# A recommendation tower: nine of 26 tables looked up by products instead of eleven, and 68 gathers instead of 62

## The edit

Unit 5 goes: tables 0 and 2 are gathered for tiles 1 to 3 too, so every tile has 17 gathers (68 in all). The first table keeps plain float32 products for its first four chunks; its second half is split into high and low like the others, and arrives after the second table. Subtractions are done in two halves, between one-hot columns. The ids' rows come from DRAM as 128 written-out copies instead of one row read 128 times. Six one-hot buffers of VectorE replace five. Layer 2 of tile 1 goes ahead of `grams(2)`; the last group of tile 3 goes ahead of one half of layer 2 of tile 2.

```diff
-UNITS = [((1, 8), 0), ((9, 10), 0), ((18, 19), 0), ((20, 22), 0), ((25,), 0),
-         ((0, 2), 1)]
+UNITS = [((1, 8), 0), ((9, 10), 0), ((18, 19), 0), ((20, 22), 0), ((25,), 0)]
-CHUNKS = [8, 8, 8, 8, 8, 10]
+CHUNKS = [8, 8, 8, 8, 8]
-RAWS, TABLE_RING, RING_DVE = 3, 4, 5
+SPLITS = [1, 0] + list(range(2, TABLES))
+RAWS, TABLE_RING, RING_DVE = 3, 4, 6
+HALF = CHUNKS[0] // 2 * 128
...
-                sizes = [4, 4, 4, 2, 1]
+                sizes = [4, 4, 4, 4, 1]
...
-            eng.dma_start(id_rows[u][:, :], bass.AP(onehot_ids.tensor, sum(size[:u]), [[0, P], [1, size[u]]])
-                          ).then_inc(id_rows_loaded[u], 16)
+            eng.dma_start(id_rows[u][:, :], onehot_ids[:, sum(size[:u]):sum(size[:u + 1])]).then_inc(id_rows_loaded[u], 16)
...
-            load_table(0)
+            sp.dma_start(whole[:, 0:HALF], first_rows[:, 0:HALF]).then_inc(table_loaded[0], 16)
             load_table(1)
+            sp.dma_start(whole[:, HALF:], first_rows[:, HALF:]).then_inc(rest_loaded, 16)
+            load_table(2)
             load_id_rows(sp, 1)
-            load_table(2)
...
-                        if k == 0:
+                        if k == 0 and c < CHUNKS[0] // 2:
...
                             mm = pe.matmul(to, whole[:, c * DIM:(c + 1) * DIM], hot.bitcast(F32)[:, i * width:(i + 1) * width],
-                                           start=(c == 0), stop=(c == CHUNKS[u] - 1))
+                                           start=(c == 0), stop=False)
+                            continue
...
             grams(0)
-            look_up(5, range(CHUNKS[5]))
             fold(0)
...
+            layer_2(1, 0)
 
             grams(2)
-            layer_2(1, 0)
             layer_2(1, 1)
...
             layer_2(2, 0)
+            turn_groups(3, range(4, GROUPS[3]))
             layer_2(2, 1)
-            turn_groups(3, range(4, GROUPS[3]))
...
+            def rest_of_table(k, half):
+                n, source = SPLITS.index(k), table_rows(k)
+                width = source.shape[1] // 2
+                cols = slice(width * half, width * (half + 1))
...
+                rest = dve.tensor_tensor(table_lo[(k - 1) % TABLE_RING][:, cols], source[:, cols], upper[n % 2][:, cols],
+                                         ALU.subtract)
+                if half == 1:
+                    rest.then_inc(lo_ready, 1)
...
+            def unit_and_tables(u, a, b):
+                make_hot(u, range(0, 2))
+                mask_table(a)
+                rest_of_table(a, 0)
+                make_hot(u, range(2, 3))
+                rest_of_table(a, 1)
+                make_hot(u, range(3, 5))
+                mask_table(b)
+                rest_of_table(b, 0)
+                make_hot(u, range(5, 6))
+                rest_of_table(b, 1)
+                make_hot(u, range(6, 7))
...
-            load_id_rows(act, 0)
             act.activation(touched[:, :], ones[:, 0:1], ACT.Abs)
```

More of the change, by code:

```diff
@@ L90, in dlrm_tower @@
         raw = [sb(f"raw{i}", [P, in_ring(RAWS, i)]) for i in range(RAWS)]
-        upper = [sb(f"upper{i}", [P, in_ring(2, i)]) for i in range(2)]
+        upper = [sb(f"upper{i}", [P, max(chunks_of[k] for k in SPLITS[i::2]) * DIM]) for i in range(2)]
         table_hi = [sb(f"table_hi{i}", [P, in_ring(TABLE_RING, i)], F32R) for i in range(TABLE_RING)]
@@ L163, in dlrm_tower, with table_rows @@
         moves_of = [2 if u == FRONT - 1 else 1 for u in range(len(UNITS))]
+        def table_rows(k):
+            return whole[:, HALF:] if k == 0 else raw[(k - 1) % RAWS][:, 0:chunks_of[k] * DIM]
         def looked_up_bank(u):
@@ L206, in load_table @@
                 rows = tables[LOOKED_UP[k]].rearrange("(p c) d -> p (c d)", c=chunks_of[k])
-                if k == 0:
[L208 to L211, removed]
                 if k > RAWS:
-                    sp.wait_ge(lo_ready, k - RAWS)
+                    sp.wait_ge(lo_ready, SPLITS.index(k - RAWS) + 1)
                 sp.dma_start(raw[(k - 1) % RAWS][:, 0:chunks_of[k] * DIM], rows).then_inc(table_loaded[k], 16)
+            first_rows = tables[LOOKED_UP[0]].rearrange("(p c) d -> p (c d)", c=chunks_of[0])
             sp.dma_start(ids_sb[:, :, :], ids_tiles).then_inc(ids_loaded, 16)
-            load_table(0)
+            sp.dma_start(whole[:, 0:HALF], first_rows[:, 0:HALF]).then_inc(table_loaded[0], 16)
             load_table(1)
+            sp.dma_start(whole[:, HALF:], first_rows[:, HALF:]).then_inc(rest_loaded, 16)
+            load_table(2)
             load_id_rows(sp, 1)
-            load_table(2)
             load_table(3)
@@ L288, in look_up @@
                             pe.wait_ge(embedded, sum(moves_of[:u]))
[L289 to L296, removed]
-                            mm = pe.matmul(to, whole[:, c * DIM:(c + 1) * DIM], hot.bitcast(F32)[:, i * width:(i + 1) * width],
-                                           start=(c == 0), stop=(c == CHUNKS[u] - 1))
[L299 to L304, removed]
+                        if k == 0 and c < CHUNKS[0] // 2:
+                            if c == 0:
+                                pe.wait_ge(table_loaded[0], 16)
+                            mm = pe.matmul(to, whole[:, c * DIM:(c + 1) * DIM], hot.bitcast(F32)[:, i * width:(i + 1) * width],
+                                           start=(c == 0), stop=False)
+                            continue
+                        begin = 0 if k > 0 else CHUNKS[0] // 2
+                        if c == begin:
+                            pe.wait_ge(hi_ready, SPLITS.index(k) + 1)
+                            pe.wait_ge(lo_ready, SPLITS.index(k) + 1)
+                        cols = slice((c - begin) * DIM, (c - begin + 1) * DIM)
+                        pe.matmul(to, table_hi[(k - 1) % TABLE_RING][:, cols], hot[:, i * width:(i + 1) * width],
+                                  start=(c == 0), stop=False)
+                        mm = pe.matmul(to, table_lo[(k - 1) % TABLE_RING][:, cols], hot[:, i * width:(i + 1) * width],
+                                       start=False, stop=(c == CHUNKS[u] - 1))
                     if i == len(fs) - 1:
@@ L509, in make_hot, with mask_table, split_table @@
                                       row_id[CHUNKS[u]][:, c:c + 1], None, ALU.is_equal).then_inc(hot_dve_ready, 1)
[L511 to L514, removed]
+            def mask_table(k):
+                n, source = SPLITS.index(k), table_rows(k)
+                dve.wait_ge(table_loaded[k] if k > 0 else rest_loaded, 16)
                 if n >= 2:
                     dve.wait_ge(hi_ready, n - 1)
-                dve.tensor_scalar(up.bitcast(U32)[:, 0:width], from_raw.bitcast(U32)[:, 0:width], HIGH_BITS, None,
+                dve.tensor_scalar(upper[n % 2].bitcast(U32)[:, 0:source.shape[1]], source.bitcast(U32), HIGH_BITS, None,
                                   ALU.bitwise_and).then_inc(upper_ready, 1)
+            def rest_of_table(k, half):
+                n, source = SPLITS.index(k), table_rows(k)
+                width = source.shape[1] // 2
+                cols = slice(width * half, width * (half + 1))
                 dve.wait_ge(upper_ready, n + 1)
-                if n >= TABLE_RING:
+                if k >= TABLE_RING:
                     dve.wait_ge(hot_dve_used, HOTS[unit_of[k - TABLE_RING] + 1])
-                dve.tensor_tensor(table_lo[n % TABLE_RING][:, 0:width], from_raw[:, 0:width], up[:, 0:width],
-                                  ALU.subtract).then_inc(lo_ready, 1)
+                rest = dve.tensor_tensor(table_lo[(k - 1) % TABLE_RING][:, cols], source[:, cols], upper[n % 2][:, cols],
+                                         ALU.subtract)
+                if half == 1:
+                    rest.then_inc(lo_ready, 1)
+            def split_table(k):
+                mask_table(k)
+                rest_of_table(k, 0)
+                rest_of_table(k, 1)
+            def unit_and_tables(u, a, b):
[10 more added lines that the diff above has]
+                make_hot(u, range(6, 7))
             def move_h1(t):
@@ L564, in _ @@
             split_table(1)
+            split_table(0)
             make_hot(0, range(4, 7))
@@ L567, in _ @@
             split_table(3)
[L568 to L577, removed]
-            make_hot(3, range(4, 7))
[L579 to L583, removed]
+            unit_and_tables(1, 4, 5)
+            unit_and_tables(2, 6, 7)
+            make_hot(3, range(0, 2))
+            mask_table(8)
+            rest_of_table(8, 0)
+            make_hot(3, range(2, 4))
+            rest_of_table(8, 1)
+            make_hot(3, range(4, 7))
+            make_hot(4, range(0, 7))
             move_groups(dve, copy, xt_dve, 1, range(0, 2))
-            make_hot(5, range(3, 5))
             move_gram(dve, copy, gram_dve, 0, (0, 1))
-            make_hot(5, range(5, 9))
             some_pairs(0)
@@ L600, in _ @@
             move_groups(dve, copy, xt_dve, 2, range(3, GROUPS[2]))
+            move_h2(1)
```

(19 more changed lines are left out.)

## The computation

```python
e = jnp.stack([tbl_0[ids[:, 0]], ..., tbl_25[ids[:, 25]]], axis=1)      # 512 x 26 x 128
combined = jnp.concatenate([e, r_dense_x[:, None, :]], axis=1)           # 512 x 27 x 128
z = jnp.einsum('bfd,bgd->bfg', combined, combined)[:, TRIU_I, TRIU_J]    # 351 pairs
h = jnp.concatenate([z, r_dense_x], axis=1)                              # 512 x 479
h = jnp.maximum(h @ W_top1 + b_top1, 0.0)                                # 512 wide
h = jnp.maximum(h @ W_top2 + b_top2, 0.0)                                # 256 wide
y = h @ W_top3
```

## The kernel as it stood

| what | value |
|---|---|
| time, median of 3 runs | 112.67 us (112.59 to 112.96) |
| the profiled execution: its own time / span of its records | 112.9 us / 111.1 us |
| TensorE matmul (PE) busy | 102.9 us (93%) |
| VectorE (DVE) busy | 72.2 us (65%) |
| ScalarE (ACT) busy | 55.9 us (50%) |
| GpSimd (POOL) busy | 66.7 us (60%) |
| granted TensorE clock | 1.0 |

### Its profile

How to read it: one execution, slowest core, us unless ns; L and a number is a source line. 1 busy time by engine, 2 the same in 40 slices (tenths; PEclk the granted TensorE clock), 3 DMA queues, 4 the chain that set the end, 5 groups by cost and what they waited for, 6 DMA issues and landing times.

```text
span 111.1 us, 2529 instructions
## 1 busy us (share of the span) xinstructions
PE 102.9 (93%) x1034; PEld 87.5 (79%) x1034; DVE 72.2 (65%) x136; ACT 55.9 (50%) x100; POOL 66.7 (60%) x69
## 2 busy tenths in 40 slices
PE   5978999999999899999999999999799999899892
PEld 5943657888678568689998899989699897868970
DVE  5489999999999987999952356332265422085211
ACT  4083076993995775979704353451263523272021
POOL 2788777877877877777777777776777300000000
PEclk9999999999999999999999999999999999999999
DMA  1799999999785411111211111211121100000000
GB/s 46 196 416 385 371 339 340 242 356 341 267 280 164 175 50 47 47 32 47 62 55 55 47 53 55 63 47 53 47 71 53 47 0 0 6 0 6 0 0 1
DMA packets 6121, 13.51 MB, mean 122 GB/s; under 512 B 1919, under 2 KB 2687, under 8 KB 6110
## 3 DMA queue, kind: packets, MB, share of 16 engines
q1 hardware_dynamic: 3982, 9.03, 24.3%
q0 software_dynamic: 1984, 4.07, 12.0%
q10 hardware_dynamic: 144, 0.26, 1.1%
HBM read 13.35 MB, written 0.00 MB: 120 GB/s over the span
## 4 chain that ended last, share of the span: by engine, by line
PE 55%; DVE 20%; issue 11%; DMA 6%; ACT 5%; SPq 1%; DVEq 0%; ACTq 0%
PE bank_a L340 14%; DVE hot_dve L508 12%; PE bank_m L381 10%; PE bank_m L392 6%; DMA raw<-in_table 6%; DVE upper L518 5%; PE bank_m L301 4%; PE bank_m L303 4%; PE bank_a L349 4%; PE bank_t L320 3%; PE bank_m L373 3%; PE bank_t L400 2%; PE bank_a L301 1%; PE bank_a L358 1%; DVE table_lo L524 1%
## 5 line engine op out<-in xcount | busy, mean ns | idle before, releaser
L258 POOL DMA_INDIRECT x<-in_table,ids_sb x62 | 66.0, 1065 | 20.0 <-issue 18.3
L508 DVE TENSOR_SCALAR hot_dve<-id_rows,row_id 128x1024 fp32r<-128x1024 int16 (+2 forms) x44 | 27.6, 683 | 3.1 <-DMA id_rows<-in_onehot_ids 1.8
L301 PE MATMUL bank_a<-hot_dve,table_hi 128*128 128x512 f32 x49 | 20.9, 427 | 1.0 <-DVE hot_dve L508 0.5
L303 PE MATMUL bank_a<-hot_dve,table_lo 128*128 128x512 f32 x49 | 19.1, 391 | 0.0
L340 PE MATMUL bank_a<-xt 128*64 128x54 f32 x512 | 15.8, 223 | 1.3 <-issue 0.7
L340 PEld LDWEIGHTS bank_a<-xt 128*64 128x64 f32 x512 | 15.3, 138 | 2.0 <-issue 1.0
L498 DVE COPY gram<-bank_a 32x216 f32<-32x216 f32 (+1 forms) x24 | 10.7, 448 | 8.3 <-PE bank_a L340 7.9
L644 ACT CAST table_hi<-upper 128x1024 fp32r<-128x1024 f32 (+1 forms) x10 | 10.9, 1091 | 6.0 <-DVE upper L518 5.8
L623 ACT COPY gram<-bank_a 32x216 f32<-32x216 f32 (+1 forms) x24 | 9.4, 391 | 8.3 <-PE bank_a L340 7.6
L301 PEld LDWEIGHTS bank_a<-hot_dve,table_hi 128*128 128x128 f32 x49 | 9.2, 188 | 5.0 <-issue 2.0
L524 DVE TENSOR_TENSOR table_lo<-raw,upper 128x1024 fp32r<-128x1024 f32 (+1 forms) x10 | 12.8, 1279 | 0.3
(11 more groups left out here) (50 smaller groups left out, 113.7 us busy)
## 6 DMA issues: line engine op xcount, KB each, us to landing
raw<-in_table SPq DMA_DIRECT2D x8, 512.0 KB, 7.3
raw<-in_table SPq DMA_DIRECT2D x2, 640.0 KB, 4.0
x<-in_table,ids_sb POOLq DMA_INDIRECT x62, 2.8
id_rows<-in_onehot_ids SPq DMA_DIRECT2D x3, 256.0 KB, 9.7
w1p_sb<-in_w_pairs SPq DMA_DIRECT2D x1, 756.0 KB
whole<-in_table SPq DMA_DIRECT2D x2, 256.0 KB, 5.4
w_sb<-in_w SPq DMA_DIRECT2D x1, 512.0 KB
id_rows<-in_onehot_ids ACTq DMA_DIRECT2D x1, 256.0 KB, 4.8
```

The costliest lines, as they stand in the source:

```text
L258: pool.indirect_dma_start(x[t % 2][:, s - min(K_OF[t % 2::2]), :], None, tables[f][:, :], bass.IndirectOffsetOnAxis(ap=ids_sb[:, t, f:f + ...
L301: pe.matmul(to, table_hi[j][:, c * DIM:(c + 1) * DIM], hot[:, i * width:(i + 1) * width], start=(c == 0), stop=False)
L303: mm = pe.matmul(to, table_lo[j][:, c * DIM:(c + 1) * DIM], hot[:, i * width:(i + 1) * width], start=False, stop=(c == CHUNKS[u] - 1))
L508: dve.tensor_scalar(hot_dve[n % RING_DVE][:, 0:width], id_rows[u][:, :], row_id[CHUNKS[u]][:, c:c + 1], None, ALU.is_equal).then_inc(hot_d ...
```

## On the chip

Faster: a run takes 0.56% less time than it did.

The changed kernel takes 112.08 us (median of 20 runs; 112.84 us for the kernel before, measured beside it): a ratio of 0.9944, 95% interval 0.9926 to 0.9962. That is 0.8 us less, where 114.3 us was forecast.

The account below looks back on a forecast made before the run. It took GpSimd's gathers to become the bound: the last starts at 86.5 + 7.5 - 1.2 = 92.8 us and lands at 95.6, last grams at 96.5 instead of 94.92, so +1.6 us: 114.3 us, range 112.8 to 115.7.

Parts of the forecast that it names:

- the gathers become the bound: Around the last gathers: TensorE would wait some microseconds for rows, with the last grams starting at 96.5 instead of 94.92 us.
- TensorE alone would save some 7.8 us: If TensorE alone set the end: unit 5's 7.2 us gone, six transposes of about 0.11 us added, VectorE's 1.3 us saved.
- VectorE saves about 1.3 us ahead of the first grams: VectorE's early stretch: one split of the 1,250-row tables less, the split of half a table more; about 1.3 us saved.
- Six more gathers cost 7.5 us: GpSimd: six added gathers at the late part's pace of 1.25 us each, 7.5 us in all.
- VectorE's lighter middle may give back 1.2 us: GpSimd's gathers are slower while VectorE is busy (1.52 us against 0.94); less VectorE work may return 1.2 of the 7.5 us.
- A landing of 2.8 us: Last gather: starting at about 92.8 us, its rows land at 95.6 us, by the median landing of 2.8 us.
- 0.93 us from the last transpose to the last grams: TensorE near the end: this 0.93 us, as before, puts the last grams at 96.5 instead of 94.92 us.
- The tail from the last grams to the end, 16.2 us: Behind the last grams: the 16.2 us to the span's end stay unchanged.
- the some 4.7 us of slack: Kernel before: the last row is there at about 89.3 us, its transpose starts at 93.99, leaving some 4.7 us.
- the prediction had 92.8: Start of the last gather on GpSimd after the change: about 86.5 + 7.5 - 1.2 = 92.8 us.

## Review

### Why the prediction was wrong

It said that the gathers become the bound; that was right. The direction came out wrong all the same, because it mis-sized how much faster the gathers become.

- **TensorE alone would save some 7.8 us, and that doesn't arrive: right in the main.** With tile 3's gathers left out, the changed kernel takes 106.27 us, 6.5 us under the kernel before; with them, 112.08 us. Tile 2's pairwise products (its grams) still start 5.6 us sooner than before (73.68 against 79.25 us), the last tile's only 0.4 us sooner (94.51 against 94.92): from about 82 us on TensorE waits for rows.
- **VectorE saves about 1.3 us ahead of the first grams: too much, and without weight.** They start 0.5 us sooner (48.12 against 48.59 us).
- **Six more gathers cost 7.5 us: right.** The 62nd gather of the changed kernel starts at 82.77 us and the 68th at 90.25, 7.48 us apart.
- **"VectorE's lighter middle may give back 1.2 us" of that: the step that failed, by its size.** The last gather started at 90.25 us, 3.8 us later than before (86.49), not 6.3. Taken from 86.49 + 7.48, that is 3.7 us given back, although the first gather started 0.87 us later (3.71 against 2.84 us). The middle gave about what was forecast: the 29th to the 40th gather, which before ran beside the work for unit 5 (the two tables that are now gathered), took GpSimd 13.2 us before and 11.8 after. What the sum had at nothing is the front: the first 28 gathers took GpSimd 32.0 us before and 28.8 after, and most of that is due to the subtractions (which split the tables into high and low parts) in two halves, a part of the change that got no term. The prediction had one slow gather among its rows, 1.52 us in the middle, and didn't ask what the slow gathers of the first 40 us had met: a subtraction of 1,024 columns, 1.23 us long; a gather that started 0.5 us into one took 1.56 us, and 1.03 us beside the same subtraction in halves. In the kernel before, the halves alone moved the last gather from 86.49 to 83.45 us; in the changed kernel, subtractions in one piece put it from 90.25 back to 92.78 us and the time to 115.09 us. No run took the going of unit 5's work by itself.
- **A landing of 2.8 us (from a gather's issue to its rows), and 0.93 us from the last transpose to the last grams: small errors.** The late gathers land in 2.6 us. From the last transpose to the last grams it is 1.09 us, with half of a layer 2 between them.
- **The tail from the last grams to the end, 16.2 us, is unchanged: right**, 16.2 us in both profiles.
- **What it left out: the clock.** Waiting for gathers took TensorE to half its clock, and layer 1 of tile 2 took 5.05 instead of 2.69 us. With TensorE kept busy in the waits by matmuls whose result is not used, the clock stayed at 1.0 and the time was 111.98 us, nearly the same: then TensorE waits for the later gathers instead. The clock comes with 0.5 us in the executions in which it falls most (112.45 us against 111.97 in the others), and with nothing in the rest.

The main cause of the measured outcome, then: after the change GpSimd's gathers set the end. The six more would have cost 7.5 us; the subtraction in halves makes the gathers reach their end 2.5 to 3.0 us sooner, and the rest of the relief and the some 4.7 us of slack that they had before (from the last landing to the last transpose) make it a gain of 0.4 us at the last grams of the profiled executions (94.92 to 94.51), 0.8 us in the median times. Without the halves the same change is a loss: 115.09 us against 112.77 us for the kernel before. Its last gather then starts at 92.78 us, where the prediction had 92.8; that it fits so closely is partly luck, since the first gather also started 0.83 us later than before, which the sum did not have.

### What to carry to other kernels

When an engine becomes the bound through a change, price each of its instructions from the stretch in which it runs, and ask of the slow ones what they had met; a change elsewhere that shortens what they meet is part of the sum. A long instruction on a neighbour engine can be cut in two to let others through, at about 0.07 us for each cut here; it pays only where what it lets through sets the end (in the kernel before, the halves alone took 113.38 us against 112.77). And TensorE's lowered clock behind a wait has its full price only where nothing else ends later than the slow work: here, beside outstanding gathers, it came with 0.5 us at most, while with tile 3's last six gathers left out, layer 1 of tile 2 took 4.22 instead of 2.69 us behind the last landing.

### What the runs showed of the hardware

- An indirect DMA on GpSimd is held up by a subtraction with two inputs in SBUF on VectorE, and by the length of the single instruction rather than the amount of work: 1.56 us beside one piece of 1.23 us, 1.03 us beside two pieces of 1.29 us together, from the same start. The Trainium skill, "SBUF — State Buffer", section "Who interferes with whom", says that a VectorE instruction with two SBUF inputs contends with a GpSimd instruction that reads SBUF; this pair of traces agrees. The Trainium skill, same page, section "SBUF: two separate sides", says that whichever starts first has the shared ports for the whole instruction; the pair agrees in that the length of the single piece counted. The delay, 0.53 us, is less than the 0.74 us of the subtraction that were left when the gather started. The Trainium skill, same page, "Who interferes with whom", also says that in its own probe such a subtraction's kind (`tensor_tensor`) did not stall DMA; the gather at 20.6 us took 0.53 us longer beside the whole subtraction, so for indirect DMAs the measurement decides.
- Not every gather beside a whole subtraction is delayed: those in the lines above started about 0.5 us into it, while one that started 0.24 us ahead of a subtraction (22.01 against 22.25 us, whole subtractions in the changed kernel) took 1.02 us. Which part of a gather has to wait was not tried.
- The ids' rows in 128 written-out copies, the new order of the loads, the sixth one-hot buffer and the split of the first table's second half were not tried by themselves. The gathers started 0.87 us later after the change, and no run shows which of these did it.
